# Scores and attend for a whole tile at once, in alternate units, with the output projection at the end of even units

## The edit

Scores of both halves of a tile are issued together, in even units, over all 512 columns of the two banks; attend of both halves together, in odd units, over the same 512 columns. The mask matmuls become one pair of 512 columns for a tile instead of a pair of 256 for a unit, and are issued ahead of the scores, between the two transposes of o. The output projection moves from the middle of an even unit to its end, right behind the scores; all the feed-forward stays in odd units. DVE takes the differences of the first half at the end of an even unit and those of the second half in the next odd unit, behind the addition of the projected output; both scalings of attend's outputs come at the start of an even unit. ACT has its order changed to match, and the three transpose banks get a new order of use. Removed lines that stand in the listing above are left out here, and so is the code that only moves into a function.

```diff
-V_LAG, M_LAG, T_LAG, P_LAG, A_LAG, O_LAG, WO_LAG = 2, 6, 7, 9, 10, 10, 12
+V_LAG, M_LAG, T_LAG, S_LAG, P_LAG, WO_LAG = 2, 6, 7, 8, 9, 12
+A_LAG = (11, 10)
+O_LAG = (12, 11)
...
-        o_sb = sb("o_sb", [128, 512])
+        o_sb = sb("o_sb", [128, 2, 512])
...
+            if n % 2 == 0:
+                T_USES += [("o0", n), ("o1", n), ("v", n), ("p", n)]
+            else:
+                if n == LN_AT:
+                    T_USES.append(("ln", n))
+                if n == LNB_AT:
+                    T_USES.append(("lnb", n))
+                T_USES += [("v", n), ("p", n)]
...
+            def masks(g, n):
+                u = unit(g, n, T_LAG)
+                wait(pe, o_copied, u - 3)
+                wait(pe, subbed, u - 1)
+                mask = mask_w[:, 0 if tslot(n, T_LAG) == 0 else 1, :].rearrange("p (o c) -> p o c", o=1).to_broadcast([128, 2, 256])
+                for par in range(2):
+                    nc.tensor.matmul(ps[:, S_BANK + par, :], ident_b[:, :], mask, start=True, stop=False, skip_group_check=True)
...
+                wait(pe, ck, unit(g, n, T_LAG) + 1)
+                base = tslot(n, T_LAG) % 2 * 128
+                for h in range(2):
+                    kt = kT[:, h]
+                    s = slot(n, T_LAG + 1 - h, 2)
+                    for hp in range(4):
+                        col = h * 256 + hp * 64
+                        for w in range(4):
+                            for par in range(2):
+                                rows = slice(64 * par, 64 * par + 64)
+                                m = nc.tensor.matmul(ps[WIN * w:WIN * w + WIN, S_BANK + par, col:col + 64],
+                                                     qT[rows, s, hp, WIN * w:WIN * w + WIN], kt[rows, hp, base + WIN * w:base + WIN * w + 64],
+                                                     start=False, stop=True, skip_group_check=True)
+                    m.then_inc(scored, 1)
...
+                u, tile = unit(g, n, A_LAG[1]), tslot(n, A_LAG[1])
+                wait(pe, vw_edge[tile % 2], u // 4 * 32 + 32)
+                wait(pe, vw_ready[tile % 2], u // 4 * 128 + 128)
                 wait(pe, cp, u + 1)
-                wait(pe, o_copied, u)
-                wait(pe, subbed, at_most(unit(g, n, T_LAG), NUNITS))
...
+                wait(pe, o_copied, u - 1)
+                wait(pe, subbed, at_most(u + 3, NUNITS))
+                for h in range(2):
+                    s = slot(n, A_LAG[h], 2)
+                    for hp in range(4):
+                        col = h * 256 + hp * 64
+                        for w in range(4):
+                            for par in range(2):
+                                rows = slice(64 * par, 64 * par + 64)
+                                m = nc.tensor.matmul(ps[WIN * w:WIN * w + WIN, S_BANK + par, col:col + 64],
+                                                     pT[rows, s, hp, WIN * w:WIN * w + WIN], vw[rows, tile % 2, w, (4 * h + hp) * 64:(4 * h + hp) * 64 + 64],
+                                                     start=True, stop=True, skip_group_check=True)
+                    m.then_inc(attended, 1)
...
+                    if n % 2 == 0:
+                        transposed_o(g, n, 0)
+                        if live(unit(g, n, T_LAG), NUNITS):
+                            masks(g, n)
+                        transposed_o(g, n, 1)
+                        if live(unit(g, n, V_LAG), NUNITS):
+                            project(g, b, layer, n, 2)
+                        transposed_p(g, n)
+                        if live(unit(g, n, T_LAG), NUNITS):
+                            scores(g, n)
+                        if live(tile_of(g, n), NTILES):
+                            output(g, b, layer, n)
+                    else:
+                        if n == LN_AT and ffn:
+                            wait(pe, res1, (g - 1) * TILES)
+                            transposes(g, "ln", n, state(prev_batch(b, 2), 0, SEQ), tlf)
+                        if n == LNB_AT and ffn:
+                            wait(pe, xt_normed, g - 1)
+                            transposes(g, "lnb", n, xt[:, :, :].rearrange("p t d -> p (t d)"), tlb)
+                        feed_forward(g, b, layer, n, 0)
+                        if live(unit(g, n, V_LAG), NUNITS):
+                            project(g, b, layer, n, 2)
+                        if live(unit(g, n, A_LAG[1]), NUNITS):
+                            attend(g, n)
+                        feed_forward(g, b, layer, n, 1)
+                        transposed_p(g, n)
...
                     if n % 2 == 0:
...
+                        copy_p(g, n, (n - 1) % UPB, P_LAG + 1)
...
+                        if now:
+                            square(g, n, 0)
+                        copy_qk_transposed(g, n)
+                        copy_o(g, n, 0)
+                        copy_o(g, n, 1)
+                        if now:
+                            square(g, n, 1)
...
+                        copy_v(g, n)
+                        copy_p(g, n, n, P_LAG)
...
+                    else:
+                        exponential(g, n, P_LAG)
+                        if now:
+                            square(g, n, 0)
+                        copy_qk_transposed(g, n)
...
+                        exponential(g, n, S_LAG)
+                        gate_copy(g, b, layer, n, 0)
+                        if now:
+                            square(g, n, 1)
+                        copy_v(g, n)
+                        gate_copy(g, b, layer, n, 1)
...
+            def outputs_of_heads(g, n, h):
...
+                    dve.wait_ge(attended, u // 2 * 2 + 2)
+                    dve.wait_ge(inverted, u + 1)
+                    wait(dve, to, u - 1)
+                    O = ps[:, S_BANK:S_BANK + 2, 256 * h:256 * h + 256].rearrange("p b (a c) -> p a b c", a=4)
+                    nc.vector.tensor_tensor(o_sb[:, h, :].rearrange("p (a b c) -> p a b c", a=4, b=2), O,
+                                            rinv[:, s, :].rearrange("p (a b o) -> p a b o", b=2, o=1).to_broadcast([128, 4, 2, 64]), ALU.mult).then_inc(o_copied, 1)
...
+            def differences(g, n):
...
+                    dve.wait_ge(scored, u // 2 * 2 + 2)
+                    S = ps[:, S_BANK:S_BANK + 2, 256 * h:256 * h + 256].rearrange("p b (a c) -> p b a c", a=4)
+                    nc.vector.tensor_reduce(smax[:, s, :].rearrange("p (b a) -> p b a", b=2), S, AX.X, ALU.max).then_inc(maxed, 1)
...
+                    nc.vector.tensor_tensor(dsub[:, s, :].rearrange("p (a b c) -> p b a c", a=4, b=2), S,
+                                            smax[:, s, :].rearrange("p (b a o) -> p b a o", b=2, o=1).to_broadcast([128, 2, 4, 64]), ALU.subtract).then_inc(subbed, 1)
...
+            def add_attention(g, n):
...
+                    dve.wait_ge(wo_done, T + 1)
...
+                    if n % 2 == 0:
...
+                        step(g, n, 0)
+                        outputs_of_heads(g, n, 0)
+                        outputs_of_heads(g, n, 1)
...
+                        if now:
+                            rotary(g, n, 0)
...
+                        if now:
+                            sums_of_squares(g, n, 0)
...
+                        invert(g, n, P_LAG + 1)
+                        sums(g, n)
...
+                        if now:
+                            rotary(g, n, 1)
...
+                        if now:
+                            sums_of_squares(g, n, 1)
...
+                        invert(g, n, P_LAG)
...
+                        differences(g, n)
+                    else:
+                        add_attention(g, n - 1)
+                        step(g, n, 0)
+                        differences(g, n)
+                        if now:
+                            rotary(g, n, 0)
...
+                        if now:
+                            sums_of_squares(g, n, 0)
...
+                        a_times_gate(g, n, 0)
+                        sums(g, n)
...
+                        if now:
+                            rotary(g, n, 1)
...
+                        if now:
+                            sums_of_squares(g, n, 1)
...
+                        if n == 7 and live(g - 3, BODIES):
+                            add_feed_forward(g, b)
+                        if n == LN_AT and ffn:
+                            dve.wait_ge(clf, g - 1)
+                            ln_statistics(xt, lnv_bodies, bn_done, ag_done, xt_normed, g - 2)
...
+                        a_times_gate(g, n, 1)
```

More of the change, by code:

```diff
@@ L472, in transposes @@
                 m.then_inc(done, 1)
-            def scores(g, n):
[L476 to L492, removed]
@@ L550, in feed_forward, with output, transposed_o, transposed_p @@
                     m.then_inc(down_done, 1)
+            def output(g, b, layer, n):
+                T = tile_of(g, n)
+                wait(pe, co, 2 * T + 2)
+                wait(pe, res1, T)
+                if n in (0, 2):
```

(198 more changed lines are left out.)

144 lines of the change are left out of this document (71 added, 73 removed).

## The computation

```
for i in range(6):
    x = attn_layer(shift_tokens(x), Wqkv[i], q_scale[i], k_scale[i], Wo[i]) + x
    x = ffn_layer(shift_tokens(x), ...) + x
# attn_layer: 16 heads of 64, windows of 32 queries over 64 keys (own window and the one before)
q, k, v = split(x @ Wqkv)                # 128 -> 3 x 1024
q = l2norm(q) * qs; k = l2norm(k) * ks   # and a rotary turn of both
sim  = q @ k.T * 8, masked; attn = softmax(sim)
out  = (attn @ v) @ Wo                   # 1024 -> 128
# ffn_layer: xn = layernorm(x); a, g = split(xn @ W1 + b1); (a * gelu(g)) @ W2 + b2   # 128 -> 2 x 341 -> 128
```

## The kernel as it stood

| | before |
|---|---|
| median of three, us | 3523.07 (3518.66 to 3529.74) |
| profiled execution, us | 3525.28 |
| its span, us | 3523.5 |
| PE busy, us | 3241.9 (92%) |
| PEld busy, us | 2539.0 (72%) |
| DVE busy, us | 2816.8 (80%) |
| ACT busy, us | 2640.4 (75%) |
| POOL busy, us | 2878.6 (82%) |
| mean granted TensorE clock | 0.983 of full |
| share of the ending chain | PE 54%, DVE 19%, issue 14%, ACT 11%, POOL 2% |

### Its profile

How to read it: one execution, slowest core, us unless ns; L and a number is a source line. 1 busy time by engine, 2 the same in 40 slices (tenths; PEclk the granted TensorE clock), 3 DMA queues, 4 the chain that set the end, 5 groups by cost and what they waited for, 6 DMA issues and landing times.

```text
span 3523.5 us, 159255 instructions
## 1 busy us (share of the span) xinstructions
PE 3241.9 (92%) x64656; PEld 2539.0 (72%) x64656; DVE 2816.8 (80%) x6588; ACT 2640.4 (75%) x4953; POOL 2878.6 (82%) x2552
## 2 busy tenths in 40 slices
PE   3899999999998999999999999999999999999968
PEld 2677777777777777777777777777777777777735
DVE  7787888878788877888887788888788887887746
ACT  4687777777787778777877778787777777788635
POOL 4998888888888888898888889888888888898600
PEclk9999999999999999999999999999999999999989
DMA  3122322222232222232222222222232222222201
GB/s 88 51 63 67 82 74 60 71 65 63 79 80 52 78 66 63 73 83 58 75 65 64 70 78 70 55 72 63 66 81 75 62 69 64 64 74 63 70 18 39
DMA packets 170000, 235.44 MB, mean 67 GB/s; under 512 B 44486, under 2 KB 65476, under 8 KB 169284
## 3 DMA queue, kind: packets, MB, share of 16 engines
q1 hardware_dynamic: 169284, 225.30, 24.4%
HBM read 21.75 MB, written 2.10 MB: 7 GB/s over the span
## 4 chain that ended last, share of the span: by engine, by line
PE 54%; DVE 19%; issue 14%; ACT 11%; POOL 2%; ACTq 0%; DVEq 0%; DMA 0%; POOLq 0%
PE ps L464 12%; PE ps L471 11%; PE ps L586 8%; PE ps L510 7%; PE ps L549 4%; PE ps L489 4%; PE ps L522 4%; DVE t L923 3%; DVE smax L1108 3%; ACT qk L703 3%; DVE roots L949 2%; DVE dsub L1112 2%; DVE gate L1014 2%; ACT L729 2%; DVE bst L878 1%
## 5 line engine op out<-in xcount | busy, mean ns | idle before, releaser
L1196 POOL TENSOR_TENSOR qk<-qk,rot 128x512 f32<-128x512 f32 x768 | 989.5, 1288 | 135.1 <-DVE t L923 131.5
L1199 POOL TENSOR_TENSOR qk<-qk,t 128x512 f32<-128x512 f32 x768 | 985.6, 1283 | 69.3 <-DVE t L923 9.5
L923 DVE TENSOR_TENSOR t<-ps,rot 128x512 f32<-128x512 f32 x768 | 527.6, 687 | 392.7 <-ACT qk L703 382.3
L1209 POOL TENSOR_TENSOR qk<-qk,roots 128x512 f32<-128x512 f32 x768 | 791.8, 1052 | 6.6 <-DVE roots L995 6.6
L764 ACT ACTIVATE pT<-ps 128x512 f32<-128x512 f32 x384 | 229.9, 599 | 549.6 <-PE ps L471 549.6
L464 PE MATMUL ps<-wqkv_hi,xh 128*128 128x512 f32 x1152 | 567.7, 493 | 59.9 <-ACT qT L738 44.3
L932 DVE TENSOR_REDUCE roots<-sq 128x8 f32<-128x512 f32 x768 | 521.7, 679 | 0.0
L706 ACT ACTIVATE sq<-qk 128x512 f32<-128x512 f32 x768 | 485.1, 632 | 24.4
L703 ACT ACTIVATE qk<-ps 128x512 f32<-128x512 f32 x768 | 456.7, 595 | 61.6 <-PE ps L464 61.5
L471 PE MATMUL ps<-ident,qk 128*128 128x128 f32 x3072 | 462.7, 274 | 14.8 <-POOL qk L1209 11.9
L471 PEld LDWEIGHTS ps<-ident,qk 128*128 128x128 f32 x3072 | 380.1, 141 | 129.6 <-POOL qk L1209 16.6
(11 more groups left out here) (117 smaller groups left out, 6027.5 us busy)
## 6 DMA issues: line engine op xcount, KB each, us to landing
vw<-v_sb SPq DMA_DIRECT2D x1152, 128.0 KB
vw<-v_sb SPq DMA_DIRECT2D x768, 64.0 KB, 2.1
wqkv_raw<-L_ffn_Wqkv SPq DMA_DIRECT2D x36, 256.0 KB, 3.4
qk<-L_attn_X SPq DMA_DIRECT2D x16, 256.0 KB, 2.8
wo_sb<-L_ffn_Wo SPq DMA_DIRECT2D x6, 512.0 KB, 4.2
out<-t SPq DMA_DIRECT2D x8, 256.0 KB, 2.3
w_raw<-L_ffn_W SPq DMA_DIRECT2D x6, 341.0 KB, 3.1
w_sb<-L_ffn_W SPq DMA_DIRECT2D x12, 57.0 KB
```

What stands on the lines that cost most here:

```text
L923: nc.vector.tensor_tensor(t2[:, s, kind, :].rearrange("p (h a d) -> p h a d", a=2, d=DH // 2), x, sin, ALU.mult).then_inc(rotated, 1)
L1196: nc.gpsimd.tensor_tensor(x, x, cos, ALU.mult).then_inc(cos_done, 1)
L1199: nc.gpsimd.tensor_tensor(y, y, t2[:, s, kind, :], ALU.add).then_inc(summed, 1)
L1209: nc.gpsimd.tensor_tensor(x, x, r, ALU.mult).then_inc(normed, 1)
```

## Expected

It took TensorE (PE), busy 758.0 of 800 us, as the loop's limit. About 88 us of waits and 77 us of block exits made 165 us, of which a bit over half was kept: 3430 us, range 3365 to 3515.

## Timing with the edit

Run time went up by 0.95%.

| | before | after |
|---|---|---|
| median, us | 3522.36 (3518.66 to 3529.74) | 3553.38 (3546.73 to 3562.29) |
| ratio after / before | | 1.0095 (95% interval 1.0077 to 1.0113) |
| span of the profiled execution, us | 3523.5 | 3544.9 |
| PE busy, us | 3241.9 (92%) | 3125.5 (88%) |
| mean granted TensorE clock | 0.983 | 0.985 |

What follows compares the result with a forecast made beforehand.

Steps and rivals of the forecast that it cites:

- PE is the limit of the loop: In the main loop, PE is busy 758.0 of 800 us, so gains need its idle time, some 5%, or shorter work.
- The waits of PE for DVE's differences ahead of attend, 70.5 us, and for the scaled outputs, 17.2 us, mostly go: Ahead of attend and of the output transposes: most of these 88 us of PE waits were expected to go.
- Joining two halves leaves two fewer exits a tile: After blocks of small matmuls: two fewer exits per tile, 0.2 us each over 192 tiles, saving about 77 us.
- DVE idles 115 us behind the output projection, in slack: At DVE's additions: waiting for the output projection idles DVE about 0.6 us a tile, 115 us in all, within its slack.
- The way to the other side that was named: Before the second differences: DVE's 115 us reach PE, transition price stays, only 70.5 us saved, about 3568 us; slower had 0.13.
- Of the two savings, 165 us together, a bit over half stays: Over the whole loop: of 165 us from shorter PE waits and fewer block exits, a bit over half is kept.

## Looking back

### Why the prediction was wrong

The forecast was 3430 us, 0.80 for faster; measured were 3553.38 us, 0.95% slower.

- *PE is the limit of the loop, and a gain must come from its idle time or from shorter work.* This held. PE was busy 94.7% of the stretch looked at, and its busy and idle time together account for the result.
- *The waits of PE for DVE's differences ahead of attend, 70.5 us, and for the scaled outputs, 17.2 us, mostly go.* The first went: 2.0 us are left. The second did not go but rose to 34.5.
- *Joining two halves leaves two fewer exits a tile from blocks of small matmuls, at 0.2 us each, and saves about 77 us.* Right in kind and size: a projection behind scores took 0.90 us, behind anything else 0.70, and PE's time in the first matmuls of the projections fell by 72 us in the loop, its busy time by 111. The Trainium skill, TensorEngine Tiling (Array Packing), Key Properties, says that changing the tiling mode drains TensorE; the 0.2 us measured between the two projections agree with it.
- *DVE idles 115 us behind the output projection, in slack.* It idled 89.3 us there, and with the addition moved behind the differences 12.2 us, which changed the time by 0.1%. The way to the other side that was named, this idle time coming through to PE and the exit price staying, is not what happened; that its 3568 us lie near the measured time is chance.
- *Of the two savings, 165 us together, a bit over half stays.* This is the step that failed. The sum took a run of twice the length to be as good as two, and had no term for what feeds it: the savings came, and 149 us of idle time for which the sum had nothing came with them. Joining both halves makes a run of 256 TensorE instructions that is done in 1.4 to 1.5 us, and the instructions come in blocks of 256 of which the next starts to be fetched when about 155 of the present one are left (the middle of a wide spread; half of the fetches lie between some 105 and 190). From the start of a fetch to the use of its instructions the trace shows 2.2 us at the least, 2.6 us in the stalled cases. Where the border of a block falls after 192 or more of a run's 256 instructions, PE stood still in 87 of 98 cases, where it falls within the first 160 in 1 of 239.

The main cause of the slowdown is this: idle time of PE that nothing in the profile released grew from 20 to 169 us in the loop. These 149 us, with 79 us of new waits for outputs, state additions and the low part of the normalised state, outweigh the 111 us of busy time and the 79 us of waits for DVE's differences and ACT's exponentials that were saved; the loop grew by 28 us. That it is the length of the runs is shown three ways. Cut in two by a projection and a set of transposes, the runs lost 88 of their 140 us of gaps; with the same projection and transposes moved as far but the runs whole, they kept 163 us and the kernel took 3697.3 us instead of 3531.16. With the distance between the halves of the scores widened, the gaps in the scores fell from 27.0 to 1.8 us while those of attend stayed. And with the block borders moved by instructions that do nothing, the gaps moved with them: with the border after 230 of the 256 instructions of each run of scores, 190 of 192 runs stood still there, 364 us in all; with it after 32, none did. The times of these last two, 3975.29 and 3958.36 us, say nothing of the change, because the instructions put in cost more than the gaps.

The Trainium skill, Runtime: NRT & Kernel Launch, Instruction fetch mechanics, gives refills of 16 KiB, 256 instructions, the next page being fetched while the present one runs. Packets and counts here agree: 513 packets and 8.40 MB. It also says that the cost of crossing a border is mostly hidden, since instructions are dispatched more slowly than they are fetched. This does not hold in these runs, where 256 small instructions take 1.4 to 1.5 us and a fetch takes 2.2 us or more until its instructions are used.

Open: no kernel was run in which the gaps are gone and everything else is as in the changed one. Each cut brought back the exit price or delayed a copy; the kernel with the runs cut in two, at 3531.16 us, is 0.2% slower than the kernel before. Whether the change would be a gain without the gaps is therefore argued from the account, not shown. Nor was it tested whether the program's other transfers lengthen a fetch, whose packet took 0.9 to 1.8 us.

### What to carry to other kernels

Count instructions as well as columns before joining blocks of tiny matmuls: blocks of 128 instructions with long work on both sides, as in the kernel before, had 12 us of such gaps in all where blocks of 256 had 140. Where a profile shows idle time in the middle of a run of ready matmuls, with nothing that ended it, look at the landings on the instruction queue and at the place of the gaps modulo the size of a refill. And moving work by one place to cut such a run is not free on engines that take their work in order: here half a run of scores, 0.8 us, put ahead of one set of transposes made the kernel 72 us slower.

### What the runs showed of the hardware that was not expected

A gap costs more than its length where the clock falls behind it. The windows of the kernel after around one gap of 2.02 us inside a run of scores (busy by engine, granted clock, DMA share, GB/s): PE is busy 0.48 of 2.5 us, and in the 4.5 us behind it the granted clock is 0.62, between the two levels of 1.2 and 2.4 GHz.

```profile
1540.00:1549.00 9.00, 9.00 (x280) 7.44 (x281) 7.62 (x17) 8.77 (x18) 8.77 (x9) 1.00 0.42 105
1549.00:1551.50 2.50, 0.48 (x29) 0.22 (x24) 0.32 (x2) 2.47 (x4) 2.50 (x3) 1.00 0.38 77
1551.50:1556.00 4.50, 4.50 (x23) 4.18 (x23) 2.55 (x5) 2.95 (x4) 3.51 (x4) 0.62 0.13 49
1556.00:1560.00 4.00, 4.00 (x100) 3.26 (x101) 3.28 (x7) 3.94 (x8) 2.58 (x2) 1.00 0.02 4
```

The output projection there took 3.15 us instead of 1.98. Over the whole span the clock is no lower than before (0.985 for 0.983), so this is no part of the difference; in the two kernels in which instructions that do nothing moved the block borders it is (0.953 and 0.947).

An instruction that does nothing is not free. The trace records 13 ns for each, but in a row they start 71 ns apart. The 17,664 of them in the first of these two kernels, 92 a tile, so take some 1250 us of the time in which TensorE's instructions are handed out (an estimate, 17,664 x 71 ns); much of it lay behind running matmuls, and the loop grew by 410 and 427 us. Where 23 of them stood between the output projection and the next projection, and the block that held them came only as the output projection ended, PE stood idle for about 1.6 us a tile, 290.5 us in all; where the same ones could run beside the output projection, 4.3 us were left.
